# Attention on eight cores: the end of a row of units goes first on VectorE, and a row's first products are made one unit late on TensorE

**Profiler page.** How to read it: one execution, slowest core, us unless ns; L and a number is a source line. 1 busy time by engine, 2 the same in 40 slices (tenths; PEclk the granted TensorE clock), 3 DMA queues, 4 the chain that set the end, 5 groups by cost and what they waited for, 6 DMA issues and landing times.

```text
span 2535.5 us, 43141 instructions; the slowest of 8 cores (2456.3 to 2535.5 us)
## 1 busy us (share of the span) xinstructions
PE 2107.3 (83%) x12823; PEld 974.4 (38%) x12823; DVE 1254.4 (49%) x2873; ACT 857.6 (34%) x1268; POOL 596.9 (24%) x552
## 2 busy tenths in 40 slices
PE   2679898898988867653798979989989798998998
PEld 1444333333333322221344434444444344444443
DVE  3655656666575656554343434434434344343442
ACT  3667676676766764421011101111111011111111
POOL 1010000000000011242333334333333343333331
PEclk9999999999999988866899999999999999999999
DMA  7699999999999859355368491771944929394111
GB/s 185 206 143 144 143 154 140 148 138 131 155 141 144 129 138 211 107 119 106 67 98 214 78 247 26 142 178 29 233 81 75 249 45 245 54 225 94 26 26 26
DMA packets 108876, 332.44 MB, mean 131 GB/s; under 512 B 46496, under 2 KB 54304, under 8 KB 99936
## 3 DMA queue, kind: packets, MB, share of 16 engines
q0 software_dynamic: 76480, 245.09, 56.7%
q1 hardware_dynamic: 32176, 84.58, 11.8%
HBM read 1216.05 MB, written 103.72 MB: 521 GB/s over the span
## 4 chain that ended last, share of the span: by engine, by line
PE 57%; DMA 16%; DVE 13%; issue 7%; ACT 2%; another core or an unknown queue 2%; SPq 1%; DVEq 1%; ACTq 0%; POOLq 0%; POOL 0%
PE psA L842 21%; PE psS L869 10%; PE psA L719 9%; DMA W<-wf,wixf 8%; DMA W<-wbs,wix 6%; PE psF L619 4%; PE psF L638 3%; PE psF L762 2%; DVE rec L1089 2%; PE psS L696 2%; DVE ts L1082 2%; DVE rec L1079 2%; PE psS L698 2%; PE psF L854 1%
## 5 line engine op out<-in xcount | busy, mean ns | idle before, releaser
L842 PE MATMUL psA<-W,xT 128*128 128x512 bf16 x3432 | 839.1, 389 | 91.2 <-DMA W<-wf,wixf 50.1
L926 ACT ACTIVATE pS<-psS 128x1024 bf16<-128x1024 f32 (+3 forms) x640 | 546.8, 896 | 328.6 <-PE psS L698 307.4
L993 ACT ACTIVATE tg<-psA 128x256 f32<-128x256 f32 x429 | 164.4, 383 | 1187.4 <-PE psA L842 1116.4
L1378 DVE TENSOR_TENSOR act<-tg,psA 128x256 bf16<-128x256 f32 x429 | 180.8, 421 | 735.5 <-ACT tg L993 651.9
L842 PEld LDWEIGHTS psA<-W,xT 128*128 128x128 bf16 x3432 | 339.3, 100 | 522.4 <-issue 139.9
L719 PE MATMUL psA<-pS,vS 64*128 64x512 bf16 (+3 forms) x2560 | 363.8, 368 | 117.9 <-DVE ts L1082 111.5
L869 PE MATMUL psS<-W,actT 128*128 128x512 bf16 x1716 | 445.2, 382 | 0.1
L1363 DVE COPY W<-W 128x2048 bf16<-128x2048 bf16 x342 | 224.6, 693 | 41.5 <-DMA W<-wf,wixf 40.9
L696 PE MATMUL psS<-qT,kT 64*128 64x512 bf16 (+3 forms) x640 | 232.1, 365 | 7.7 <-ACT pS L926 5.5
L698 PE MATMUL psS<-qT,kT 64*128 64x512 bf16 (+3 forms) x640 | 233.3, 367 | 0.0
L719 PEld LDWEIGHTS psA<-pS,vS 64*128 64x128 bf16 x2560 | 106.2, 98 | 291.5 <-issue 241.0
(11 more groups left out here) (138 smaller groups left out, 1761.4 us busy)
## 6 DMA issues: line engine op xcount, KB each, us to landing
wbs<-wf POOLq DMA_DIRECT2D x42, 1536.0 KB, 32.9
cs<-cossin SPq DMA_DIRECT2D x64, 512.0 KB, 17.7
W<-wf POOLq DMA_DIRECT2D x11, 1536.0 KB
xin<-x SPq DMA_DIRECT2D x32, 512.0 KB, 5.5
xb<-x SPq DMA_DIRECT2D x16, 512.0 KB, 11.6
out<-x SPq DMA_DIRECT2D x16, 512.0 KB, 6.0
qT<-qT SPq DMA_DIRECT2D x64, 64.0 KB, 19.6
hToks<-hb SPq DMA_DIRECT2D x16, 256.0 KB
```

The lines of the kernel that those rows point to most:

```text
L842: ins = p.matmul(psA[n % 2][:, :], xT[:, b % 2, dt, :], W(place, 512 * dt, 512), start=(dt == 0), stop=(dt == DT - 1))
L926: s.activation(pS[:, gu % NP, :, c0:512], psS[gu % 2][:, :].rearrange("p (a q) -> p a q", a=2)[:, :, c0:512], AF.Exp, scale=0.125).then_in ...
L1378: v.tensor_mul(act[:, n % 2, :], tg[:, n % 2, :], psA[n % 2][:, 256:512]).then_inc(S["act"], 1)
```

**Timings so far.**

| what | value |
|---|---|
| time before, median of 3 | 2535.15 us (2534.01 to 2536.45) |
| the profiled execution's own time | 2537.09 us |
| its span, slowest core (core 1) | 2535.5 us |
| spans of the 8 cores | 2456.3 to 2535.5 us |
| PE busy, share of the span | 2107.3 us, 83% |
| DVE busy | 1254.4 us, 49% |
| ACT busy | 857.6 us, 34% |
| PE, 500 to 600 us (attention) | 89.11 us busy, granted clock 1.00 |
| PE, 900 to 1000 us (attention, last pair) | 66.17 us busy, granted clock 0.81 |

**Computes.**

```python
x = x + attn(layernorm(x))     # causal attention, 16 heads of 64, rotary q and k
x = x + ffn(layernorm(x))      # 8 experts, the best 2 per token, silu(gate) * up, then down
# x: (4, 4096, 1024); inside attn:
scores = einsum('bhsd,bhtd->bhst', q, k) / sqrt(hd)
attn = softmax(where(causal, scores, -inf))
out = einsum('bhst,bhtd->bhsd', attn, v)
```

**Modification.** A step's products are now named by `due`: the first unit of a row is left out of its step and made one step later, right ahead of the products of the row's second unit. On VectorE, for the first seven pairs, the step in which a row ends does `attended` (a due piece of a quotient, then `halves`) ahead of `values` and `rope`; in other steps it stays behind them. For the last pair VectorE's order stays, and only TensorE's changes.

```diff
+def due(g):
+
+    def first(x):
+        return unit(x % SU)[2] == 0
+
+    late = [g - LAG - 1] if g > LAG and first(g - LAG - 1) else []
+    return late + ([g - LAG] if g >= LAG and not first(g - LAG) else [])
...
# TensorE, pairs 0 to 6
-                        if gu >= LAG:
-                            products(gu - LAG)
+                        for x in due(gu):
+                            products(x)
...
# TensorE, last pair
                     if u < SU + LAG:
-                        products(gu - LAG)
+                        for x in due(gu):
+                            products(x)
...
# VectorE, pairs 0 to 6
                         gu = SU * k + u
+
+                        j, h, i = unit((gu - LAG) % SU)
+                        ends = gu >= LAG and i == 4 * j + 3
+                        if ends:
+                            attended(gu - LAG)
                         if u - 3 in B_AT and k < 6:
                             values(k // 2 + 1, 8 * (k % 2) + B_AT[u - 3])
                         if u == 2 and k:
                             rope(k, 11)
                         if u - 2 in A_AT and A_AT[u - 2]:
                             rope(k + 1, A_AT[u - 2] - 1)
-                        attended(gu - LAG)
+                        if not ends:
+                            attended(gu - LAG)
```

**After the run.** Change in run time: -0.63%.

With the change the kernel took 2521.83 us (median of 16 runs, the kernel before 2537.34 us in its 16); the ratio is 0.9937, 95% interval 0.9921 to 0.9952, about 16 us less. Some executions of every kernel here run with one die at a lower clock and take much longer; the ratios leave them out, so medians printed beside them can lie far from what the ratio says.

A forecast was written before the change was run, and what follows sets the result against it. The prediction held that TensorE sets attention's pace, waiting most for VectorE's emptying of psA. Savings of 18 + 2 + 2 = 22 us, some lost in waits for ScalarE, were taken as 20, giving 2515 us, range 2498 to 2531.

The forecast's parts named there:

- TensorE sets the pace of attention, and its wait of 1.86 us for the emptying of psA at 60 rows is where the change acts.: In attention, a row's first products waited for VectorE's emptying of psA 60 times, 111.5 us in all, TensorE's largest wait.
- The gap is filled with scores worth 0.22 us at full speed.: At row ends, one more unit's scores run ahead of the late products, taking 0.22 us of TensorE at full speed.
- 64 rows, 14 to 26 us, say 18.: Scores in TensorE's gap, counted over 64 rows of attention, were to save 14 to 26 us, taken as 18.
- 0.4 us at rows in the slower clock.: In gaps after a long wait TensorE runs at the slower clock, where the scores are worth about 0.4 us.
- 2 us through ScalarE, which restarts sooner.: ScalarE gets a unit to exponentiate during the gap and restarts sooner, counted as 2 us.
- VectorE's order matters at one row end of a pair only, for the additions' 0.8 us.: The order matters where the values' additions stood before the emptying: one row end in six pairs, 2 x 0.418 us each.
- The ceiling of "about 4 us" for 6 x 0.8: Most that VectorE's new order could save at one row end of a pair over six pairs; 2 us was counted.
- VectorE's part counts 2 us, since the longest gaps shrink but stay long enough to keep their slow clock.: VectorE's new order counted 2 us; the longest gaps (3.79 us) shrink but stay long enough to keep TensorE's slow clock.
- The other side: two products in a row starve ScalarE, 2541 us.: Products behind the wait delay the third unit's scores; ScalarE loses 0.44 us at 64 rows, 2541 us; chance of slower 0.06.
- TensorE's term: Saving from scores run in TensorE's gap at row ends of attention, taken as 18 us.

**Why the prediction was right in its time and wrong in its split.**

The main cause of the outcome: attention got shorter by 15.3 us, through two parts of about equal worth. TensorE's later products alone brought 10.3 us by the end of attention (ratio 0.9958), VectorE's order alone 9.2 us (ratio 0.9954), and both 15.3 us (ratio 0.9937). Most of VectorE's part came through TensorE's clock in one row of each pair of heads. (A row is a run of units of one head and one block of queries, and the emptying is VectorE's three operations that free psA behind it. A row is named here by the step of its pair of heads in which its emptying stands; the lengths are means over pairs 1 to 6 and 8 cores.) The forecast was 2515 us from 2535.15, 20 us less; 16 came, inside the range of 2498 to 2531.

- *TensorE sets the pace of attention, and its wait of 1.86 us for the emptying of psA at 60 rows is where the change acts.* Right: that wait fell from 111.5 to 84.6 us.
- *The gap is filled with scores worth 0.22 us at full speed.* Right where it could be seen: with TensorE's part alone four of the five long rows of a pair were shorter by 0.21 to 0.28 us. The wait fell by more, 1.20 to 0.88 us at such a row end: scores that stand alone in the gap took 0.32 us off the wait, but off the row only 0.21, about the 0.22 us that they would have taken in the stream. So the time fell by less than the wait.
- *64 rows, 14 to 26 us, say 18.* Too large; it is the first mis-sized term. TensorE's part measured 10.3 us. Of the eight row ends of a pair, that of step 7 gave nothing (8.95 us with and without; VectorE bounds that row), that of step 19 0.04 us (why it gave so little is open); the eight rows of the last pair gave nothing that can be told from the 190 to 204 us of single cores. Counting every row was the error: the row end of step 7, whose wait is set by a VectorE that is busy throughout, gave nothing to a filler on TensorE.
- *0.4 us at rows in the slower clock.* Right about where it can be read: in pair 6 the row of step 11 took 8.34 us before and 7.98 to 8.00 us with TensorE's part alone, both at a granted clock of 0.67, 0.34 us or a little more, against 0.22 at full clock (5.88 and 5.66 us). It holds in few rows of a pair, so it adds little: that row became 0.20 us shorter on average.
- *2 us through ScalarE, which restarts sooner.* Not shown by any run. TensorE's waits for ScalarE in attention were small with and without (5.5 us before, 7.8 after), so ScalarE did not set the pace.
- *VectorE's order matters at one row end of a pair only, for the additions' 0.8 us.* The place was right: the new order in step 7 alone shortened pairs 1 to 6 to 641.6 us against 640.1 with it at all row ends and 649.8 before. The direct gain was 0.53 us a row, 3.2 us in six pairs (all of it in pairs 1 to 5, 0.64 us each; pair 6 has no additions). The ceiling of "about 4 us" for 6 x 0.8 is 4.8 us when multiplied out.
- *VectorE's part counts 2 us, since the longest gaps shrink but stay long enough to keep their slow clock.* This step failed. VectorE's part measured 9.2 us. In pairs 1 to 6, where it measured 9.7 us, some 6 of them are not the additions but the clock (4.2 us in the row of step 11, 1.6 in that of step 27): behind the wait of step 7, the next row ran at full clock in 1 of 48 cases before, in 19 with VectorE's part alone, in 12 with both, and a row at full clock takes 5.66 to 5.88 us in place of 7 to 8.6. That the row of step 11 is long by the clock and not by a backlog was shown by giving TensorE useless scores in that wait, all else as before: 33 of 48 rows then took 5.87 to 6.11 us, and the kernel got faster (ratio 0.9971, 0.9946 to 0.9995) with more work in it. The Trainium skill, "TensorE: Matmul & The Clock Gate", section "HAM oscillation — how this bites in real kernels", tells of the same pattern, waits after which the next stretch of matmuls starts at half rate each time; the traces agree in the main (a granted clock of 0.74 in the row behind a wait of 5.21 us, pair 4 of the kernel before, and a lowered clock in 47 of the 48 such rows; in 13 of the 47 the first four products still took 0.61 us, and the clock fell behind them).
- *The other side: two products in a row starve ScalarE, 2541 us.* It did not happen with one unit late. With a row's first two units late TensorE waited 34.2 us for ScalarE (7.8 with one) and ScalarE 149.4 us for products (17.9 with one), but ScalarE's idle time in all went only from 304.8 to 317.6 us, and the ratio was 0.9907.

The parts are less than their sum (7.8 and 9.7 us alone in pairs 1 to 6, 14.2 together). Three pieces are seen: with both, the row that ends in step 39 is 15.01 us instead of the 14.86 of TensorE's part alone, behind a row end (step 27) where the additions now come after the emptying; that is 0.9 us in six pairs. The row of step 67 gained 0.20 us with both, but 0.28 and 0.11 with the parts alone, 1.1 us in six pairs. And the row of step 11 gained 0.71 us with both against 0.20 and 0.70 alone, another 1.1 us: with both fewer of these rows kept the full clock (12 against 19). Why the clock stays up in one pair and falls in the next, in like waits, was not settled.

So the total was right partly by luck, because two errors cancelled: TensorE's term was too large by about 8 us, VectorE's too small by about 7.

**What to carry to other kernels.**

Price a filler by what it would cost in the stream, and only at the waits whose other side is not bound by an engine that is busy all through; the profile's wait can fall by more than the time does (21.6 us of wait for 10.3 us of time here). Price a long wait of TensorE by the matmuls behind it too: look at the granted clock and the length of the stretch after each wait, because a small shift that keeps the clock up (0.67 us here) can be worth more than itself (9.7 us in pairs 1 to 6, of which 3.2 were the shift). When a wait is emptied altogether, look for the next semaphore in line: here the additions of the values took over.

**What the runs showed of the hardware that was not expected.**

In the kernel before, a row of 37 matmuls behind a long wait took 5.88 us at a granted clock of 1.00 and 7.3 to 8.6 us where the clock was 0.77 to 0.64 on average. Fourteen useless pairs of score matmuls in that wait kept the clock at 0.98 or more in 33 of 48 cases and made the kernel faster (ratio 0.9971), while the row with the wait itself kept its 8.95 us. The fall does not go by the length of the last wait alone: in the kernel after, on core 5, a wait of 2.80 us before 592.41 us was followed by a row at 1.00,

```profile
592.41 0.93 PE L728 MATMUL psA<-pS,vS 64*128 64x512 bf16 x8 [2.80 <-DVE ts L1092]
```

one pair later on the same core a wait of 2.83 us was followed by a row at 0.62, and before the change a wait of 2.42 us (core 0, pair 6) had product matmuls at the slow rate behind it, four in 1.04 us in place of 0.61.
